# Query products of a recurrent layer on GpSimd, with the terms of each sum side by side

## The edit

The query products move from VectorE to GpSimd, which reads a copy of the query in SBUF that ScalarE makes and scales (take_query). The product is written transposed within a block, as (n, i, j): consecutive numbers of the read land 8 numbers (32 bytes) apart, and the eight terms of a sum lie side by side. The two additions on GpSimd go away, and VectorE sums all eight terms with one reduction over 1024 numbers for each half. The state has two buffers used in turns, and the separate total goes away. The silu, its product and the input of the new h2 move from PSUM (mix_b) to SBUF (gate_s). The order of the work changes on four engines. The core of the diff, with the engine named where a part begins:

```diff
-        state = sb("state", [P, HALVES, HALF])
-        total = sb("total", [P, HALVES, HALF])
+        state = sb("state", [P, 2, HALVES, HALF])
...
-        out_half = sb("out_half", [P, HALVES, HALF // 2])
+        qry = sb("qry", [P, 2, DIM])
         read_sum = sb("read_sum", [P, 2, DIM])
+        gate_s = sb("gate_s", [P, 2, DIM])
...
# GpSimd
-            def fold_read(n, h):
-                gp.wait_ge(outp_done, two(n, h))
-                if n > 0:
-                    gp.wait_ge(read_ready, n)
-                a = out_half[:, h]
-                tt(a, out_prod[:, h, 0:HALF // 2], out_prod[:, h, HALF // 2:HALF], ALU.add).then_inc(folded_once, 1)
-                gp.wait_ge(folded_once, two(n, h))
-                tt(a[:, 0:HALF // 4], a[:, 0:HALF // 4], a[:, HALF // 4:HALF // 2], ALU.add).then_inc(folded_twice, 1)
+            def query_product(n, h):
+                gp.wait_ge(state_new, two(n, h))
+                gp.wait_ge(qry_taken, n + 1)
+                if n > 0:
+                    gp.wait_ge(read_ready, two(n - 1, h))
+                tt(out_prod[:, h].rearrange("p (n i j) -> p j n i", i=BLK, j=BLK),
+                   state[:, n % 2, h].rearrange("p (j n i) -> p j n i", j=BLK, i=BLK),
+                   qry[:, n % 2, h * HKEY:(h + 1) * HKEY].rearrange("p (j n) -> p j n", j=BLK).unsqueeze(3)
+                   .broadcast_to([P, BLK, HBLOCKS, BLK]),
+                   ALU.mult).then_inc(outp_done, 1)
...
             for n in range(LAST_TURN + 1):
+                if has(n - 1):
+                    query_product(n - 1, 1)
+                if has(n - 3):
+                    layer_norm2(n - 3)
+                if n in WEIGHT_TURNS:
+                    weights(WEIGHT_TURNS[n])
                 if has(n + 1):
                     retrieve(n + 1, 0)
-                if has(n - 1):
-                    fold_read(n - 1, 1)
...
+                if has(n):
+                    query_product(n, 0)
                 if n not in (0, 2) and has(n + 2):
                     unit_key(n + 2)
                 if has(n + 1):
                     retrieve(n + 1, 1)
...
-                if has(n - 2):
-                    layer_norm2(n - 2)
-                if has(n):
-                    fold_read(n, 0)
...
# TensorE: the order of a turn
                 if 0 < n < STEPS:
                     retrieved(n, 1)
                     value(n, 1)
                     delta(n, 1)
                 if before is not None:
-                    fold(before, FOLD_CUTS[0] if before > 0 else 0, FOLD_CUTS[1])
+                    fold(before, 0, FOLD_CUT)
...
-                if has(n):
-                    query(n)
-                if has(n + 1):
-                    value(n + 1, 0)
-                if before is not None:
-                    fold(before, FOLD_CUTS[1], FOLD_CUTS[2])
...
                 if has(n + 1):
                     retrieved(n + 1, 0)
+                    value(n + 1, 0)
+                    delta(n + 1, 0)
                 if before is not None:
-                    fold(before, FOLD_CUTS[2], OT)
-                if has(n + 1):
-                    delta(n + 1, 0)
+                    fold(before, FOLD_CUT, OT)
...
+                if has(n + 1):
+                    query(n + 1)
...
-                if u is not None and u > 0:
-                    fold(u, 0, FOLD_CUTS[0])
...
# ScalarE
-                    act.wait_ge(outp_done, two(n - 1, h))
-                fn(state[:, h], upd[:] if n == 0 else total[:, h], ACT.Tanh).then_inc(state_new, 1)
+                mine = state[:, n % 2, h]
+                fn(mine, upd[:] if n == 0 else mine, ACT.Tanh).then_inc(state_new, 1)
+
+            def take_query(n):
+                act.wait_ge(qry_ready, n + 1)
+                act.wait_ge(gain_ok, batch_of(n) + 1)
+                if n > 1:
+                    act.wait_ge(outp_done, two(n - 2, 1))
+                fn(qry[:, n % 2], qry_b[:, 0:DIM], ACT.Copy, scale=gain[:, n:n + 1]).then_inc(qry_taken, 1)
...
-                fn(mix_b[:, DIM:2 * DIM], read_sum[:, m % 2], ACT.Silu).then_inc(silu_ready, 1)
+                fn(gate_s[:, m % 2], read_sum[:, m % 2], ACT.Silu).then_inc(silu_ready, 1)
...
+                if has(n):
+                    take_query(n)
...
-                if has(n - 2):
-                    gate(n - 2)
...
-                if 0 < n < 3:
+                if has(n + 1):
                     take_retrieved(n + 1, 0)
                 if n > 0 and has(n):
                     squash(n, 1)
-                if has(n + 1) and not 0 < n < 3:
-                    take_retrieved(n + 1, 0)
...
                 if before is not None:
                     take_part(before)
+                if has(n - 1):
+                    gate(n - 1)
...
# VectorE
             def update(n, h):
                 dve.wait_ge(outer_done, two(n, h))
+                dve.wait_ge(state_new, two(n - 1, h))
                 if n > 1:
-                    dve.wait_ge(state_new, two(n - 1, h))
-                tt(total[:, h], state[:, h], upd[:], ALU.add).then_inc(sum_done, 1)
-
-            def query_product(n, h):
...
-                stt(out_prod[:, h].rearrange("p (c i) -> p c i", i=BLK),
-                    state[:, h].rearrange("p (c i) -> p c i", i=BLK), gain[:, n:n + 1],
-                    qry_b[:, h * HKEY:(h + 1) * HKEY].unsqueeze(2).broadcast_to([P, HKEY, BLK]),
-                    ALU.mult, ALU.mult).then_inc(outp_done, 1)
-
-            def read_out(m):
-                dve.wait_ge(folded_twice, two(m, 1))
+                    dve.wait_ge(outp_done, two(n - 2, h))
+                tt(state[:, n % 2, h], state[:, (n - 1) % 2, h], upd[:], ALU.add).then_inc(sum_done, 1)
+
+            def read_out(m, h):
+                dve.wait_ge(outp_done, two(m, h))
                 if m >= 2:
                     dve.wait_ge(gated_ready, m - 1)
-                nc.vector.tensor_reduce(read_sum[:, m % 2].rearrange("p (h c) -> p h c", h=HALVES),
-                                        out_half[:, :, 0:HALF // 4].rearrange("p h (j c) -> p h c j", j=2), AX.X,
+                nc.vector.tensor_reduce(read_sum[:, m % 2, h * P:(h + 1) * P],
+                                        out_prod[:, h].rearrange("p (c j) -> p c j", j=BLK), AX.X,
                                         ALU.add).then_inc(read_ready, 1)
 
             def gated(m):
                 dve.wait_ge(silu_ready, m + 1)
-                tt(mix_b[:, DIM:2 * DIM], read_sum[:, m % 2], mix_b[:, DIM:2 * DIM], ALU.mult).then_inc(gated_ready, 1)
+                tt(gate_s[:, m % 2], read_sum[:, m % 2], gate_s[:, m % 2], ALU.mult).then_inc(gated_ready, 1)
...
-                stt(h2[:, m], x[:, m], weight[:, m:m + 1], mix_b[:, DIM:2 * DIM], ALU.mult, ALU.add,
+                stt(h2[:, m], x[:, m], weight[:, m:m + 1], gate_s[:, m % 2], ALU.mult, ALU.add,
                     accum_out=sum2[:, m:m + 1]).then_inc(h2_ready, 1)
...
+                if has(n - 1):
+                    read_out(n - 1, 0)
+                if has(n - 2):
+                    gated(n - 2)
                 if has(n - 6):
                     add_output(n - 6)
-                if has(n - 1):
-                    query_product(n - 1, 1)
                 if has(n):
                     outer(n, 1)
                     if n > 0:
                         update(n, 1)
...
-                if has(n):
-                    query_product(n, 0)
...
+                if has(n - 1):
+                    read_out(n - 1, 1)
                 if has(n - 2):
-                    gated(n - 2)
                     residual(n - 2)
...
-                if has(n - 1):
-                    read_out(n - 1)
```

More of the change, by code:

```diff
@@ L51 @@
 FOLD_TURN = 2
-FOLD_CUTS = (2, 4, 6)
+FOLD_CUT = 6
 LAST_TURN = STEPS + 4
@@ L179, in vit_tower_kernel @@
         qry_ready, outp_done = sem("qry_ready"), sem("outp_done")
-        folded_once, folded_twice, read_ready = sem("folded_once"), sem("folded_twice"), sem("read_ready")
+        qry_taken, read_ready = sem("qry_taken"), sem("read_ready")
         silu_ready, gated_ready = sem("silu_ready"), sem("gated_ready")
@@ L304, in retrieve @@
                 tt(ret_prod[:, h].rearrange("p (c i) -> p c i", i=BLK),
-                   state[:, h].rearrange("p (c i) -> p c i", i=BLK),
+                   state[:, (n - 1) % 2, h].rearrange("p (c i) -> p c i", i=BLK),
                    key[:, n, h * HKEY:(h + 1) * HKEY].unsqueeze(2).broadcast_to([P, HKEY, BLK]),
                    ALU.mult).then_inc(ret_done, 1)
-            def fold_read(n, h):
-                gp.wait_ge(outp_done, two(n, h))
+            def query_product(n, h):
+                gp.wait_ge(state_new, two(n, h))
+                gp.wait_ge(qry_taken, n + 1)
                 if n > 0:
-                    gp.wait_ge(read_ready, n)
-                a = out_half[:, h]
-                tt(a, out_prod[:, h, 0:HALF // 2], out_prod[:, h, HALF // 2:HALF], ALU.add).then_inc(folded_once, 1)
-                gp.wait_ge(folded_once, two(n, h))
```

(63 more changed lines are left out.)

## The program it belongs to

```python
def step(S, kvq):                       # per lane: S is 32 blocks of 8x8
    k_t, v_t, q_t = kvq
    k_norm = k_t / (norm(k_t, axis=-1) + 1e-06)
    retrieved = einsum('bnij,bnj->bni', S, k_norm)
    delta = v_t - retrieved
    S_new = tanh(S + einsum('bni,bnj->bnij', delta, k_norm))
    Sq = einsum('bnij,bnj->bni', S_new, q_t)
    return (S_new, Sq * silu(Sq))
...
h = tok(x)                                            # softmax weighting
h = h + recurrence(layernorm(h), W_k, W_v, W_q)
h = h + ffn(layernorm(h), W1, b1, W2, b2)             # two products, no function between
```

## The kernel as it stood

| what | value |
|---|---|
| device time, 3 runs | median 217.21 us (217.19 to 219.18) |
| the profiled execution | span 216.5 us on the slowest core, 209.3 us on the fastest |
| TensorE busy | 183.5 us (85%) |
| VectorE busy | 172.4 us (80%) |
| GpSimd busy | 148.8 us (69%) |
| ScalarE busy | 118.1 us (55%) |
| mean granted TensorE clock of the slowest core | 0.984 |
| chain that ended last, by engine | GpSimd 40%, TensorE 21%, issue 17%, VectorE 8%, ScalarE 8% |
| busy from 60 to 90 us | VectorE 28.45, GpSimd 27.81, TensorE 24.81, ScalarE 19.11 us |
| busy from 150 to 180 us | VectorE 28.05, GpSimd 27.72, TensorE 28.61, ScalarE 17.66 us |

### Its profile

The page is one execution under the profiler, slowest core; times in us unless marked ns, Lnnn a source line. Parts: engine busy times, 40 slices in busy tenths (PEclk is TensorE's granted clock), DMA queues, the critical chain, the costliest instruction groups (busy, mean ns, idle before and its releaser), DMA issues.

```text
span 216.5 us, 3191 instructions; the slowest of 8 cores (209.3 to 216.5 us)
## 1 busy us (share of the span) xinstructions
PE 183.5 (85%) x1002; PEld 149.4 (69%) x1002; DVE 172.4 (80%) x247; ACT 118.1 (55%) x284; POOL 148.8 (69%) x156
## 2 busy tenths in 40 slices
PE   0499789797977988688999998699999999969994
PEld 0268577676865967567888786578887877857772
DVE  2264897979879999999989889989899898982301
ACT  2125755468474659745646553546465564655640
POOL 1004299895589998697989898659898989718110
PEclk9999999998799999999999999799999999999999
DMA  6799999400000054003900660029005600000002
GB/s 171 188 259 336 331 319 344 167 3 2 3 0 0 0 210 182 0 0 93 345 5 0 214 223 3 0 73 351 16 2 198 241 29 0 24 22 2 26 25 73
DMA packets 7440, 24.23 MB, mean 112 GB/s; under 512 B 1280, under 2 KB 3456, under 8 KB 5376
## 3 DMA queue, kind: packets, MB, share of 16 engines
q1 hardware_dynamic: 7136, 23.64, 32.6%
q10 hardware_dynamic: 288, 0.39, 0.7%
HBM read 21.93 MB, written 2.10 MB: 111 GB/s over the span
## 4 chain that ended last, share of the span: by engine, by line
POOL 40%; PE 21%; issue 17%; DVE 8%; ACT 8%; DMA 4%; POOLq 0%; SPq 0%; ACTq 0%; DVEq 0%
POOL ret_prod L304 19%; POOL out_half L315 11%; PE fold_b L494 5%; DMA xt<-x_cols 4%; POOL key L294 3%; PE fold_b L381 3%; DVE upd L793 3%; PE mix_b L478 3%; POOL rstd L321 3%; PE mix_b L394 2%; POOL out_half L317 2%; PE rec_b L358 2%; ACT L597 2%; DVE out_prod L810 2%; PE fold_b L388 2%
## 5 line engine op out<-in xcount | busy, mean ns | idle before, releaser
L494 PE MATMUL fold_b<-w1g,w2g 128*128 128x257 f32 x256 | 66.4, 389 | 5.2 <-ACT wc L675 5.2
L304 POOL TENSOR_TENSOR ret_prod<-state,key 128x1024 f32<-128x1024 f32 x30 | 59.0, 1968 | 4.4 <-ACT state L619 4.3
L494 PEld LDWEIGHTS fold_b<-w1g,w2g 128*128 128x128 f32 x256 | 45.8, 195 | 12.6 <-issue 8.3
L793 DVE SCALAR_TENSOR_TENSOR upd<-del,gain_sq,key 128x1024 f32<-128x1024 f32 x32 | 41.0, 1280 | 4.4 <-PE del L358 4.0
L619 ACT ACTIVATE state<-total 128x1024 f32<-128x1024 f32 x30 | 31.7, 1055 | 17.7 <-DVE total L803 17.7
L315 POOL TENSOR_TENSOR out_half<-out_prod 128x512 f32<-128x512 f32 x32 | 40.8, 1276 | 0.0
L810 DVE SCALAR_TENSOR_TENSOR out_prod<-state,gain,qry_b 128x1024 f32<-128x1024 f32 x32 | 40.6, 1268 | 0.3
L803 DVE TENSOR_TENSOR total<-state,upd 128x1024 f32<-128x1024 f32 x30 | 36.6, 1220 | 1.0
L358 PE MATMUL rec_b<-ident,ret_prod 128*128 128x128 f32 x240 | 32.2, 277 | 3.1 <-POOL ret_prod L304 2.4
L358 PEld LDWEIGHTS rec_b<-ident,ret_prod 128*128 128x128 f32 x240 | 27.5, 143 | 9.4 <-POOL ret_prod L304 7.6
L321 POOL TENSOR_TENSOR rstd<-ve,mhalf 128x1 f32<-128x1 f32 x16 | 8.8, 549 | 25.8 <-ACT ve L642 25.8
(11 more groups left out here) (86 smaller groups left out, 254.9 us busy)
## 6 DMA issues: line engine op xcount, KB each, us to landing
w1g<-ffn_w SPq DMA_DIRECT2D x8, 1028.0 KB, 6.4
w2g<-ffn_w SPq DMA_DIRECT2D x8, 1024.0 KB, 8.8
xt<-x_cols SPq DMA_DIRECT2D x4, 512.0 KB, 12.4
x<-x_rows SPq DMA_DIRECT2D x4, 512.0 KB, 11.0
out<-h SPq DMA_DIRECT2D x16, 128.0 KB, 4.0
wk_rows<-w_k SPq DMA_DIRECT2D x1, 256.0 KB, 3.2
wv_rows<-w_v ACTq DMA_DIRECT2D x1, 256.0 KB, 4.3
wq_rows<-w_q SPq DMA_DIRECT2D x1, 256.0 KB, 9.5
```

Of the source, the lines that this page charges most:

```text
L304: tt(ret_prod[:, h].rearrange("p (c i) -> p c i", i=BLK), state[:, h].rearrange("p (c i) -> p c i", i=BLK), key[:, n, h * HKEY:(h + 1) * H ...
L494: last = mm(fold_b[:, 0:DIM + 1], w2g[:, g % RING, o, h * P:(h + 1) * P], w1g[:, g % RING, o, :], start=(o == 0), stop=(o == OT - 1), skip ...
L793: stt(upd[:].rearrange("p (j c) -> p j c", j=BLK).rearrange("p j (n i) -> p j n i", i=BLK), del_b[h][:, 0:P].rearrange("p (n i) -> p n i", ...
```

## On the chip

The edit cost 0.68% of the run time.

| | before | after |
|---|---|---|
| device time, 20 runs each | median 217.84 us | median 218.92 us |
| ratio of the times | | 1.0068, 95% interval 1.0046 to 1.009 |
| profiled execution, slowest core | 216.5 us | 217.3 us |
| one turn inside the recurrence | 9.79 us | 9.28 us |
| VectorE, GpSimd, TensorE busy | 172.4, 148.8, 183.5 us | 176.4, 152.3, 185.6 us |

A forecast was written before the change was run, and what follows sets the result against it. VectorE and GpSimd, both nearly full, were taken to bound the recurrence. A best turn of 9.4 us became 10.2 to 10.8 us with holds, 6 to 15 us above before over 15 turns; low end taken: 223 us, range 210 to 236.

The forecast's parts named there:

- the sign: Whole kernel: slower, 223 us; chances 0.58 slower by over 1%, 0.12 within 1%, 0.30 faster by over 1%.
- The exchange of work: Each turn: VectorE loses 3.23 us and gets 2.5 us; GpSimd loses 4.0 us and gets 3.95 us.
- The best turn, with no new wait: In the recurrence: about 9.4 us a turn against 9.79 us, 0.4 us saved, some 5 us in all.
- The step that failed: Silu product and new h2 held behind GpSimd, about 1 us each in the mean: turn 10.2 to 10.8 us.
- What it put at nothing: Four tiny VectorE instructions, 2.39 us together, served as evidence for holds elsewhere; no added cost of their own was forecast.
- Rival, the write in steps of 32 bytes: GpSimd's query products half as slow again, 2 us more a turn, near 240 us; no separate chance given.
- Rival, neither wait nor slow write: Freed VectorE time shortens every turn, for 212 us; faster by over 1% was given 0.30.

## Review

### Why the forecast had the sign right by luck and the size wrong

The forecast was 223 us, 2.7% slower, within 210 to 236 us. Measured: 218.92 us against 217.84 us, 0.7% slower (ratio 1.0068, 1.0046 to 1.009). The forecast reckoned with a hold in every turn that makes each turn longer; what made the kernel slower was another hold, in two turns, that it had not reckoned with. So the sign came out right by luck.

The main cause of the outcome is that hold in two turns of the sixteen. VectorE scales the key norms of four steps with four tiny instructions on SBUF, and in these two turns they were held up by GpSimd. Before, a pause of GpSimd ahead of its product (0.37 us) or behind it (0.61 us) let three of the four through, and they took 2.39 and 2.44 us. The change filled both pauses, the one behind with the query product, and they took 4.70 and 4.71 us, with the recurrence waiting: GpSimd then stood still for 4.2 us, TensorE for 4.4 us, and TensorE's granted clock was 0.50 right after. With the four made into one instruction the profiled execution fell from 217.3 to 205.2 us on the slowest core (204.2 us in a second run), with two to 209.9 us. The same edit on the kernel before brought only 3.3 us there. With one scaling instruction in both kernels the change is faster: by 8.0 us on the slowest core, 205.2 against 213.2 us, where one batch is still held in the kernel before, and by 5.3 us in the median of the eight cores, 202.3 against 207.6 us. With four instructions it loses all of that, and ends 0.8 us slower on the slowest core and 2.1 us slower in the median.

Point by point:

- The exchange of work was sized well. VectorE was to get two reductions of 1.25 us for 3.23 us of products and sums; each took 1.21 us. GpSimd was to get two products at 1.97 us; they took 2.10 us.
- The best turn, with no new wait, was put at 9.4 us from the work of VectorE and GpSimd. The turn came out at 9.28 us, with the wait in it. That the two lie so close is partly luck: TensorE, which the forecast left out, was busy for 9.54 of 10 us before and for 9.95 of 10 us after.
- The step that failed: the silu product and the new h2 were to be held, "each loses up to 2 us and about 1 us in the mean", and so "a turn of 10.2 to 10.8 us", 6 to 15 us in all. The product with the silu and the new h2 were held, as forecast, but by 0.51 and 0.35 us in the mean (0.93 against 0.42 us, 0.83 against 0.48 us). And that did not lengthen a turn: it was 9.28 us, shorter than the 9.79 us before. With the second SBUF input of both taken away, and the silu product and its share of the new h2 so left out of the output, they took 0.41 and 0.47 us, and the turn stayed 9.27 us. TensorE was busy for 9.95 of 10 us in both kernels, so it is the likely bound of the turn; no run relieved it to show that. The forecast had taken VectorE and GpSimd alone as the engines that could bound a turn.
- What it put at nothing: the lines of the trace that showed a hold were of the scalings themselves. They were used as a sample of what would happen to other instructions, and not asked what the fuller GpSimd would do to those four.
- Rival, the write in steps of 32 bytes, half as slow again and near 240 us: with it, and with a read in another order, a product took 0.13 us more (2.10 against 1.97 us), not 1 us.
- Rival, neither wait nor slow write, for 212 us, 5 us less than before: its turn was nearly right, and with one scaling instruction in both kernels the change was worth 5.3 us in the median of the cores. It missed the scalings just as the forecast did.
- The Trainium skill ("SBUF — State Buffer", Who interferes with whom) says that a VectorE instruction with two SBUF inputs contends with a GpSimd one that reads SBUF, and that one in a two-port mode, which a scaling by a scalar can enter, does too, the later one blocking fully. The traces agree with both: 0.93 us against 0.41 us for the silu product with two and with one SBUF input, and 4.70 us against 0.68 us for four scalings with GpSimd in the way and out of it. In which mode the scalings ran, no run here shows.

### What to carry to other kernels

When work moves to an engine that others must get past, list every instruction that was already held by it, above all rows of tiny ones, and ask which pause of that engine let them through: when it is filled, they pay. Make such a row one instruction before the move (even one can be caught: 2.12 us in place of 0.28 us on two cores of eight in the kernel before), and look for the engine that will bound the shorter turn; a hold on another engine costs only what exceeds its slack.

### What the runs showed of the hardware that was not expected

- A row of small VectorE instructions was held one by one. One, two and four instructions over the same 128 numbers took 0.80, 2.66 and 4.70 us beside a GpSimd that ran a key scaling of 0.91 us and products of 1.97 and 2.08 us without a gap: as each GpSimd instruction ended one VectorE instruction got through, and the next stood until the following one ended. With nothing in the way one took 0.28 us and four took 0.68 us.
- The hold works the other way too. GpSimd's scaling of a key took 0.73 us in the mean from 150 to 180 us before and 0.89 us after, where the new h2 with its two SBUF inputs stood beside it.
- After TensorE had stood idle for 4.3 to 4.4 us its granted clock was 0.50 over the 4 us that followed, 1.2 GHz in place of 2.4, and the eight products that sum a half's planes took 1.97 us in place of 1.09 us. The turn after each stall was 2.3 to 2.6 us longer than without it on the slowest core. The kernel before had this once too: TensorE was idle for 2.5 us until 137.37 us, and its granted clock was 0.50 from 139 to 141 us.
- A GpSimd product written in steps of 32 bytes took 2.05 us at the least and 2.09 us in the median, against 1.97 us for one written in order; the two also read in different orders.
